# Graph attention layer on one core: source terms by table lookup for half of the block pairs, and rings of eight blocks

## The chip, the cores and the metric

One core of a Trainium2 chip runs the whole program. The metric is device microseconds from the start to the end of one execution; less is better. The granted clock of TensorE is a share of its full 2.4 GHz.

## The reference

`x` has 50000 rows (nodes) of 768 floats, which are 12 heads of 64. 25000 edges, sorted by destination, lead from `src` to `dst`. Per head, with `W_fc`, `W_res` of 64x64 and `attn_l`, `attn_r` of 12x64:

```python
ft = einsum('nhd,ed->nhe', hh, W_fc)
a1 = einsum('nhd,hd->nh', ft, attn_l)
a2 = einsum('nhd,hd->nh', ft, attn_r)
e = leaky_relu(a1[src] + a2[dst], 0.2)
ee = exp(e - segment_max(e, dst)[dst])
alpha = ee / segment_sum(ee, dst)[dst]
agg = segment_sum(alpha[:, :, None] * ft[src], dst)
res = einsum('nhd,ed->nhe', hh, W_res)
out = layernorm(x + relu(res + agg))
```

`a1` are the source terms: 12 numbers for each node. Nodes without an edge have `agg` = 0.

## The kernel before

The program has a short setup and two stages, each a block in which the five engines run their own instruction lists and wait for each other by semaphores. A block ends when all engines have ended theirs.

**Setup** (lines 75 to 136). The weights are loaded, transposed on TensorE, and copied by VectorE into block-diagonal 128x128 tiles: `w_res` (two heads of `W_res` transposed; lines 127 and 128) and `w_agg`. `u_att` holds, for each 128-wide chunk of a row, the two columns that turn a chunk into its heads' attention terms, padded to 32 columns (line 135, 24 single-column copies). GpSimd clears these tiles first.

**Node stage** (lines 139 to 346). It computes `layernorm(x + relu(res))` for all nodes as if none had an edge, in 196 groups of 256 rows, each two tiles of 128 rows (`j` = 0, 1), so 392 tiles. Six groups are in flight (`S` = 6). Per tile TensorE transposes six chunks into PSUM (line 241), ScalarE copies them to `xT` (line 266), and TensorE multiplies each chunk by `w_res` (line 230); in 32-bit floats one such product is two passes, so 12 passes a tile. The projection of a tile comes after the transposes of the next one. It may start when the projection two tiles back was used (`proj_used`). VectorE adds the clipped projection to x and sums the rows in one instruction (line 283); GpSimd turns the sum into a mean (line 341), ScalarE sums squares (line 258), GpSimd the rstd (lines 331 and 334), VectorE normalises (line 318), two groups later. SP alone issues the transfers: the load of a group when its slot is free, then the store of the group six back (lines 201 and 205).

**Edge stage** (lines 349 to 902). The edges are cut into 196 blocks of 128, worked on in 98 pairs; segments that cross blocks are joined in three further short steps on 4 and 1 blocks ("levels" above 0). Each buffer is a ring of `R` = 6 blocks, three pairs (`RPAIR`). For each block GpSimd gathers the destination rows of x (`xd`) and the source rows (`xs`) by index (line 536), and scatters the finished rows to the output (line 557). TensorE transposes both (`turn_dst`, line 592; `turn_src`, line 600) through one PSUM tile, `turned`, and ScalarE copies them out (`xdT`, line 713; `xsT`, line 719). The scores of a pair are matmuls of `u_att` with `xdT` and with `xsT` (`score_part`, line 632). VectorE takes the leaky relu and two scans for the segments' maxima (`soft_top`), ScalarE the exponentials (line 745), TensorE turns the weights (lines 661 and 663) and sums denominators (line 670), VectorE multiplies the source rows by their shares (`weigh`, line 793: `y`), TensorE sums them by node (line 582), ScalarE copies the sums (line 708), and TensorE projects the node's row and its sums (lines 616 and 623). VectorE adds up (line 769) and the layernorm follows (lines 729, 864, 566, 871, 874, 757). Above level 0 the source terms come out of a small DRAM tensor, and `score_pair` adds them with a matmul by the identity (line 650).

The order on each engine is written out by hand in its `step`: TensorE works on one pair's sums and projection (`now`), on the scores of the next (`soon`) and on the transposes of the one after (`later`), interleaved. GpSimd's step issues, in order: the second xd gather of the pair two ahead, the two scatters of the pair two back, the first xs gather of the pair three ahead, the rstd of the pair one back, and the first xd and second xs gathers of the pair three ahead. Before a gather it waits for the slot: `res_set` for xd (VectorE's line 769), `y_set` for xs. VectorE copies the indices of the pair four ahead (line 898) near the end of its step. TensorE's list is written out in full; the other engines run a loop of `RPAIR` pairs with the first and last pairs written out.

Of the kernel before, what the change touches and what calls it, by code (L numbers as in the profile page):

```python
# [13 lines left out]
H, D = 12, 64  # L14
F = H * D
P = 128
C = F // P
M2 = 96 + H // 2
# [8 lines left out]
def gnn_program(nc, x, W_fc, attn_l, attn_r, W_res, cols, rows, out, LEVELS):  # L27
# [11 lines left out]

    apart_rows = nc.dram_tensor("apart_rows", [NBLK, P], fp32).ap()  # L40

    ctx = ExitStack()
    with ctx:
# [20 lines left out]
        w_res = sb("w_res", [P, P])  # L64
        w_agg = sb("w_agg", [P, P])
# [11 lines left out]
        with nc.Block() as block:  # L77
# [8 lines left out]
            def _(pool):  # L86
# [3 lines left out]
                nc.gpsimd.memset(w_agg[:], 0.0).then_inc(s_const, 1)  # L90
                nc.gpsimd.memset(u_att[:], 0.0).then_inc(s_const, 1)
                pool.wait_ge(s_const, 5)
# [9 lines left out]
            def _(pe):  # L102
                pe.wait_ge(s_const, 6)
# [16 lines left out]
            def _(dve):  # L120
# [3 lines left out]
                dve.wait_ge(s_const, 6)  # L124
# [3 lines left out]
                nc.vector.tensor_copy(w_res[D:P, D:P], fc_res[D:P, :]).then_inc(s_wset, 1)  # L128
                dve.wait_ge(s_u, 1)
                for c in range(C):  # L130
                    for i in range(2):
                        h, half_rows = 2 * c + i, slice(i * D, (i + 1) * D)
                        at = 2 * (c % 3) + i
                        for m in range(2):
                            nc.vector.tensor_copy(u_att[half_rows, m, c, at:at + 1],
                                                  ups[half_rows, m * H + h:m * H + h + 1]).then_inc(s_uc, 1)


        with ExitStack() as phase:
            def buf(name, shape, dt=fp32):  # L140
# [6 lines left out]
            part = buf("part", [P, S, 2, 1])  # L147
# [6 lines left out]
            xT_ready, xT_copied, proj_ready, proj_used = (sem(n) for n in  # L154
                ("xT_ready", "xT_copied", "proj_ready", "proj_used"))
# [38 lines left out]
            with nc.Block() as block:  # L194
                @block.sync
                def _(sp):
                    def store(lap, s):
# [3 lines left out]
                        sp.dma_start(dram_rows(out, lap, s, F)[p0:P], res[p0:P, s]).then_inc(stored[s], 16)  # L201

# [9 lines left out]
                    def flush():  # L212
# [5 lines left out]
                        for i in range(S):  # L218
                            sp.wait_ge(stored[i], 16 * (-(-(NG - i) // S)))
# [56 lines left out]
                def _(dve):  # L276
                    def step(lap, s):
                        for j in range(2):
                            t = 2 * s + j
                            dve.wait_ge(proj_ready, 2 * S * lap + t + 1)  # L280
                            if j == 0:
                                wait(dve, stored[s], 16 * lap)
                            nc.vector.scalar_tensor_tensor(  # L283
                                out=res[:, s, j, :], in0=proj_ps(t), scalar=0.0, in1=xin[:, s, j, :],
# [662 lines left out]
```

## Time and profile before

| | |
|---|---|
| median of three runs | 2038.17 us |
| lowest and highest | 2031.27, 2042.53 us |
| profiled execution | 2044.51 us, span 2042.7 us |
| granted clock, mean | 0.986 |
| busy share of the span: TensorE, ScalarE, VectorE, GpSimd | 95%, 72%, 71%, 55% |
| DMA queue of SP, of GpSimd: share of 16 engines | 42.8%, 32.9% |

All durations below come from the one profiled execution. PE is TensorE's matmul and PEld its weight load, which overlaps it; DVE is VectorE, ACT ScalarE, POOL GpSimd. `L230` is a line of the kernel. The busy time of PE counts the pipelined tail of each matmul, so the distance between two starts says more than a duration. An idle time is put down to what ended it.

### The profile page before, as it was taken

What the parts mean: (1) busy time and instruction counts of PE and PEld (TensorE: products, weight loads), DVE (VectorE), ACT (ScalarE), POOL (GpSimd) and SP (SyncE); (2) the same over time, 40 slices, a digit from 0 to 9 for tenths busy, and PEclk for the clock granted to TensorE, in tenths of its full rate; (3) what the DMA queues carried; (4) which work ended last, traced back from release to release, by engine and by line L of the source; (5) the groups of instructions that cost most, each with busy time, mean ns of one, the idle gap of its engine ahead of it and who ended that gap; (6) DMA issues with size and microseconds to landing.
All of it is one profiled execution on the core that took longest, in us unless ns stands there. A gap on an engine that the chain in (4) does not pass through costs nothing. (4 is left out here: it accounts for less than half of the span.)

```text
span 2042.7 us, 96677 instructions
## 1 busy us (share of the span) xinstructions
PE 1934.0 (95%) x36512; PEld 1835.8 (90%) x36512; DVE 1444.0 (71%) x4233; ACT 1476.6 (72%) x2383; POOL 1119.7 (55%) x1500
## 2 busy tenths in 40 slices
PE   6999999999999996899999999999999999999995
PEld 6999999999999996788888888898898888888894
DVE  5777777777777776476676666676676667766773
ACT  5888888888888886466666666666666666666663
POOL 2444444444444444466666665676676656666662
PEclk9999999999999998899999999999999999999998
DMA  6999999999999997556666666676676667767751
GB/s 245 389 394 395 392 395 394 396 394 392 394 396 390 397 395 292 167 158 170 174 188 183 194 188 188 192 206 189 197 214 199 200 189 207 210 195 211 213 163 46
DMA packets 138548, 535.71 MB, mean 262 GB/s; under 512 B 23449, under 2 KB 51771, under 8 KB 138290
## 3 DMA queue, kind: packets, MB, share of 16 engines
q1 hardware_dynamic: 90290, 323.01, 42.8%
q0 software_dynamic: 48000, 208.62, 32.9%
q8 instruction: 241, 3.95, 0.8%
q14 instruction: 17, 0.14, 0.0%
HBM read 325.37 MB, written 232.78 MB: 273 GB/s over the span
## 5 line engine op out<-in xcount | busy, mean ns | idle before, releaser
L230 PE MATMUL psum<-w_res,xT 128*128 128x128 f32 x4704 | 590.2, 275 | 2.1 <-DVE res L283 2.0
L230 PEld LDWEIGHTS psum<-w_res,xT 128*128 128x128 f32 x4704 | 557.0, 192 | 2.6 <-issue 2.2
L283 DVE SCALAR_TENSOR_TENSOR res<-psum,xin 128x768 f32<-128x768 f32 x392 | 375.4, 958 | 180.5 <-PE psum L230 180.5
L258 ACT ACTIVATE junk<-res,negmean 128x768 f32<-128x768 f32 x392 | 367.3, 937 | 90.1 <-POOL negmean L341 89.9
L341 POOL TENSOR_SCALAR negmean<-part 128x1 f32<-128x1 f32 x392 | 184.1, 470 | 412.0 <-DVE res L283 412.0
L536 POOL DMA_INDIRECT xd<-in_x_dram,idx x201 | 239.1, 1190 | 294.1 <-DVE res L769 257.0
L241 PE MATMUL psum<-ident,xin 128*128 128x128 f32 x2352 | 322.0, 273 | 8.6 <-DMA xin<-in_x_dram 8.6
L769 DVE SCALAR_TENSOR_TENSOR res<-psum,xd 128x384 f32<-128x384 f32 x402 | 208.2, 555 | 166.5 <-PE psum L623 165.7
L582 PE MATMUL psum<-same,y 128*128 128x128 f32 x2412 | 311.5, 279 | 7.9 <-issue 4.7
L266 ACT COPY xT<-psum 128x768 f32<-128x768 f32 x392 | 311.8, 795 | 9.1 <-PE psum L241 8.0
L582 PEld LDWEIGHTS psum<-same,y 128*128 128x128 f32 x2412 | 290.6, 195 | 9.3 <-issue 5.8
L708 ACT COPY aggT<-psum 128x768 f32<-128x768 f32 x201 | 160.8, 800 | 165.5 <-PE psum L582 164.8
L241 PEld LDWEIGHTS psum<-ident,xin 128*128 128x128 f32 x2352 | 271.5, 142 | 8.7 <-DMA xin<-in_x_dram 8.7
L536 POOL DMA_INDIRECT xs<-in_x_dram,idx x196 | 237.7, 1213 | 70.2 <-issue 47.6
L719 ACT COPY xsT<-psum 128x768 f32<-128x768 f32 x196 | 156.7, 799 | 159.8 <-PE psum L600 154.7
L318 DVE TENSOR_SCALAR res<-res,negmean,rstd 128x768 f32<-128x768 f32 x392 | 265.1, 677 | 2.0 <-POOL rstd L334 2.0
L557 POOL DMA_INDIRECT out_dram<-res,out_idx x201 | 208.6, 1038 | 75.2 <-issue 64.4
L623 PE MATMUL psum<-w_agg,aggT 64*64 64x64 f32 x9648 | 208.6, 221 | 30.7 <-issue 30.1
L623 PEld LDWEIGHTS psum<-w_agg,aggT 64*64 64x64 f32 x9648 | 183.5, 135 | 36.3 <-issue 34.3
L713 ACT COPY xdT<-psum 128x768 f32<-128x768 f32 x201 | 159.6, 794 | 72.9 <-PE psum L592 72.9
L793 DVE TENSOR_TENSOR y<-xs,alpha 128x768 f32<-128x768 f32 x201 | 192.4, 957 | 22.0 <-issue 10.7
L592 PE MATMUL psum<-ident,xd 128*128 128x128 f32 x1206 | 175.0, 282 | 20.7 <-DMA xd<-in_x_dram,idx 19.6
(88 smaller groups left out, 2583.6 us busy)
## 6 DMA issues: line engine op xcount, KB each, us to landing
xin<-in_x_dram SPq DMA_DIRECT2D x196, 768.0 KB, 7.4
out_dram<-res SPq DMA_DIRECT2D x195, 768.0 KB, 6.0
dst_row<-in_dst_rows_dram SPq DMA_DIRECT2D x100, 128.0 KB
apart<-apart_rows SPq DMA_DIRECT2D x402, 3.0 KB
xd<-in_x_dram,idx POOLq DMA_INDIRECT x201, 4.4
out_dram<-res,out_idx POOLq DMA_INDIRECT x201, 3.9
passed_terms<-wmd SPq DMA_DIRECT2D x200, 0.2 KB
xs<-in_x_dram,idx POOLq DMA_INDIRECT x196
```

The source lines that it names most:

```text
L230: last = nc.tensor.matmul(ps[:, c * P:(c + 1) * P], xT[:, t % 2, c * P:(c + 1) * P], w_res[:], start=True, stop=True)
L241: last = nc.tensor.transpose(xT_ps(t)[:, c * P:(c + 1) * P], xin[:, s, j, c * P:(c + 1) * P], ident[:])
L258: nc.scalar.activation(junk[:, j, :], res[:, s, j, :], ACT.Square, bias=negmean[:, s, j, :], accum_out=ssq[:, s, j, :]).then_inc(ssq_ready, 1)
L266: nc.scalar.copy(xT[:, t % 2, :], xT_ps(t)).then_inc(xT_copied, 1)
L283: nc.vector.scalar_tensor_tensor(out=res[:, s, j, :], in0=proj_ps(t), scalar=0.0, in1=xin[:, s, j, :], op0=ALU.max, op1=ALU.add, accum_out ...
L318: nc.vector.tensor_scalar(res[:, s, j, :], res[:, s, j, :], negmean[:, s, j, :], rstd[:, s, j, :], ALU.add, ALU.mult).then_inc(out_ready, 1)
L536: nc.gpsimd.indirect_dma_start(out=dest, out_offset=None, in_=x, in_offset=bass.IndirectOffsetOnAxis(ap=idx[:, e.s, k:k + 1], axis=0), bou ...
L557: nc.gpsimd.indirect_dma_start(out=out, out_offset=bass.IndirectOffsetOnAxis(ap=out_idx[:, e.s:e.s + 1], axis=0), in_=res2[:, e.s, :], in_ ...
L582: last = nc.tensor.matmul(zT[:, c * P:(c + 1) * P], y[:, b.i, c * P:(c + 1) * P], same[:, b.s, :], start=True, stop=True)
L623: last = nc.tensor.matmul(proj[to, i, c, :], aggT[at, b.i, c * P + D * j:c * P + D * j + D], w_agg[at, at], start=False, stop=(c == C - 1))
L769: last = nc.vector.scalar_tensor_tensor(out=res2[:, b.s, :].rearrange("p (c i e) -> p i c e", c=C, i=2)[:, i], in0=proj[:, i], scalar=0.0, ...
L793: nc.vector.tensor_tensor(y[:, b.i, :].rearrange("p (h d) -> p h d", d=D), xs[:, b.s, :].rearrange("p (h d) -> p h d", d=D), alpha[:, b.s ...
```

## The change

The node stage also writes a table in DRAM, `source_terms`, of 12 floats for each node: the stationary chunk is now multiplied by `w_node`, which is `w_res` with two more columns for the chunk's two heads (130 columns, `PAIR`). VectorE copies these 12 columns to SBUF and adds up in two halves, as the projection now lies in two parts of PSUM; SP stores them after the rows. In the edge stage every second pair of level 0 is "looked up": GpSimd gathers its source terms from the table by the source index, TensorE adds them to the scores by the identity, and the transposes of its source rows, their copies and the matmuls on them are left out. All rings have eight blocks, four pairs. GpSimd's step now issues both xd gathers of the pair three ahead, the scatters, the rstd, both xs gathers and, for a looked-up pair, the two gathers from the table. VectorE copies indices before the normalisation.

The diff, cut (`...` marks what is left out; waits on renumbered counts among it):

```diff
+PAIR = 2 * D + 2
...
+    table = nc.dram_tensor("source_terms", [N, H], fp32).ap()
...
+        w_node = sb("w_node", [P, C, PAIR])
...
+                nc.gpsimd.memset(w_node[:], 0.0).then_inc(s_const, 1)
...
+                for c in range(C):
+                    nc.vector.tensor_copy(w_node[0:D, c, 0:D], res_fc[0:D, :]).then_inc(s_wset, 1)
+                    nc.vector.tensor_copy(w_node[D:P, c, D:2 * D], fc_res[D:P, :]).then_inc(s_wset, 1)
                 dve.wait_ge(s_u, 1)
                 for c in range(C):
                     for i in range(2):
                         h, half_rows = 2 * c + i, slice(i * D, (i + 1) * D)
                         at = 2 * (c % 3) + i
+                        nc.vector.tensor_copy(w_node[half_rows, c, 2 * D + i:2 * D + i + 1], ups[half_rows, h:h + 1]
+                                              ).then_inc(s_uc, 1)
...
-            part = buf("part", [P, S, 2, 1])
+            part = buf("part", [P, S, 2, 2])
+            terms = buf("terms", [P, S, 2, H])
...
-                return psum[:, at:at + F]
+                return psum[:, at:at + 1024].rearrange("p (b w) -> p b w", b=2)[:, :, 0:3 * PAIR].rearrange(
+                    "p b (c w) -> p b c w", w=PAIR)
...
                         sp.dma_start(dram_rows(out, lap, s, F)[p0:P], res[p0:P, s]).then_inc(stored[s], 16)
+                        sp.dma_start(dram_rows(table, lap, s, H)[p0:P], terms[p0:P, s]).then_inc(stored[s], 16)
...
                         wait(pe, proj_used, 2 * S * lap + t - 1)
+                        wait(pe, terms_used, 2 * S * lap + t - 1)
                         ps = proj_ps(t)
                         for c in range(C):
-                            last = nc.tensor.matmul(ps[:, c * P:(c + 1) * P], xT[:, t % 2, c * P:(c + 1) * P],
-                                                    w_res[:], start=True, stop=True)
+                            last = nc.tensor.matmul(ps[:, c // 3, c % 3, :], xT[:, t % 2, c * P:(c + 1) * P],
+                                                    w_node[:, c, :], start=True, stop=True)
...
-                            nc.vector.scalar_tensor_tensor(
-                                out=res[:, s, j, :], in0=proj_ps(t), scalar=0.0, in1=xin[:, s, j, :],
-                                op0=ALU.max, op1=ALU.add, accum_out=part[:, s, j, :]).then_inc(proj_used, 1)
+                            ps = proj_ps(t)
+                            nc.vector.tensor_copy(terms[:, s, j, :].rearrange("p (b c w) -> p b c w", b=2, c=3),
+                                                  ps[:, :, :, 2 * D:PAIR]).then_inc(terms_used, 1)
+                            for b in range(2):
+                                cut = slice(b * (F // 2), (b + 1) * (F // 2))
+                                last = nc.vector.scalar_tensor_tensor(
+                                    out=res[:, s, j, cut].rearrange("p (c w) -> p c w", c=3),
+                                    in0=ps[:, b, :, 0:2 * D], scalar=0.0,
+                                    in1=xin[:, s, j, cut].rearrange("p (c w) -> p c w", c=3),
+                                    op0=ALU.max, op1=ALU.add, accum_out=part[:, s, j, b:b + 1])
+                            last.then_inc(proj_used, 1)
...
-            R = 6
+            R = 8
...
+                    self.looked_up = self.level == 0 and self.k % 2 == 0
...
+                    def gather(e, dest, k, done, source=x):
...
                     def step(pair):
-                        if (b := pair(2)) and b.w > 1:
-                            take_dst(b.blks[1])
+                        if b := pair(3):
+                            hold(pool, idx_set, b.p + 1)
+                            for e in b.blks:
+                                take_dst(e)
...
-                        if b := pair(3):
-                            hold(pool, idx_set, b.p + 1)
-                            take_src(b.blks[0])
...
                         if b := pair(3):
-                            take_dst(b.blks[0])
-                            if b.w > 1:
-                                take_src(b.blks[1])
+                            for e in b.blks:
+                                take_src(e)
+                            if b.looked_up:
+                                for e in b.blks:
+                                    hold(pool, score_done, e.p - RPAIR + 1)
+                                    gather(e, edge_terms[:, e.s, 0:H], 0, terms_in, table)
...
                     def turn_src(b):
+                        if b.looked_up:
+                            return
...
                             score_part(b, 1, xdT, lambda e: e.s)
-                            pe.wait_ge(xsT_set, b.blks[-1].n + 1)
+                        if not b.level and not b.looked_up:
+                            pe.wait_ge(xsT_set, b.blks[-1].turned + 1)
                             last = score_part(b, 0, xsT, lambda e: e.i)
                         else:
                             for e in b.blks:
-                                pe.wait_ge(terms_in[e.s], 16 * ((e.n - LEVELS[0]) // R + 1))
+                                pe.wait_ge(terms_in[e.s], 16 * reads_of_terms(e.n))
...
-                                        ident[:], start=True, stop=True)
+                                        ident[:], start=bool(b.level), stop=True)
...
                     def take_src(b):
+                        if b.looked_up:
+                            return
...
                             take_weights(soon)
+                        if b := pair(4):
+                            nc.vector.tensor_copy(idx[:, b.slots, :], all_cols[:, b.pick(), :]).then_inc(idx_set, 1)
                         if before:
                             normalise(before)
...
                             weigh(soon.blks[0])
-                        if b := pair(4):
-                            nc.vector.tensor_copy(idx[:, b.slots, :], all_cols[:, b.pick(), :]).then_inc(idx_set, 1)
```

## Rows read from the trace of the kernel before

**Rows 1.** Busy us (instructions) of PE, PEld, DVE, ACT, POOL; clock, DMA share, GB/s, by stretch.

```profile
100.00:600.00 500.00, 500.00 (x4514) 500.00 (x4512) 391.19 (x753) 443.63 (x753) 227.32 (x501) 1.00 1.01 394
...
1200.00:1900.00 700.00, 668.77 (x17257) 613.29 (x17249) 482.19 (x1763) 456.54 (x705) 447.27 (x412) 1.00 0.68 200
```

**Rows 2.** Waits of the node stage, 100 to 600 us: total, times, longest.

```profile
DVE res L283 <- PE psum L230: 109.2, 251, 0.5
ACT junk L258 <- POOL negmean L341: 55.9, 251, 0.3
```

**Rows 3.** Timeline of the node stage: start, us, engine, line, operation [idle before].

```profile
501.02 0.96 DVE L283 SCALAR_TENSOR_TENSOR res<-psum,xin 128x768 f32<-128x768 f32 x1 [0.53 <-PE psum L230]
...
501.38 1.50 PE L230 MATMUL psum<-w_res,xT 128*128 128x128 f32 x12
...
501.90 0.68 DVE L318 TENSOR_SCALAR res<-res,negmean,rstd 128x768 f32<-128x768 f32 x1
...
502.72 0.82 PE L241 MATMUL psum<-ident,xin 128*128 128x128 f32 x6
...
503.37 1.50 PE L230 MATMUL psum<-w_res,xT 128*128 128x128 f32 x12
```

**Rows 4.** Groups of the edge stage, 1200 to 1900 us: busy, mean ns | idle before.

```profile
L536 POOL DMA_INDIRECT xs<-in_x_dram,idx x118 | 143.0, 1212 | 36.0 <-issue 28.7 <-DVE var L864 7.3
L536 POOL DMA_INDIRECT xd<-in_x_dram,idx x117 | 140.3, 1199 | 179.4 <-DVE res L769 156.5 <-issue 16.1 <-DVE y L793 6.8
...
L557 POOL DMA_INDIRECT out_dram<-res,out_idx x118 | 121.9, 1033 | 35.9 <-issue 35.9
...
L566 POOL TENSOR_TENSOR rstd<-var,half 128x2 f32<-128x2 f32 x59 | 43.1, 730 | 1.6
...
L871 DVE TENSOR_TENSOR shift<-negmean,rstd 128x1 f32<-128x1 f32 x59 | 9.2, 156 | 16.7 <-POOL rstd L566 16.0
```

**Rows 5.** Timeline of the setup, VectorE.

```profile
6.34 0.23 DVE L128 COPY w_res<-psum 64x64 f32<-64x64 f32 x1
6.60 3.06 DVE L135 COPY u_att<-psum 64x1 f32<-64x1 f32 x24
```

**Rows 6.** Timeline of the edge stage, VectorE.

```profile
1511.88 0.55 DVE L769 SCALAR_TENSOR_TENSOR res<-psum,xd 128x384 f32<-128x384 f32 x1
...
1512.36 0.08 DVE L769 DVE_READ_ACCUMULATOR res<-psum,xd 128x1 f32 x1
1512.36 0.17 DVE L778 COPY passed_sums<-aggT 128x12 f32 x1
```

**Rows 7.** DMA packets in the fill, 13 to 23 us, and the node stage, 100 to 600.

```profile
DMA packets 783, 4.22 MB, mean 422 GB/s; under 512 B 90, under 2 KB 90, under 8 KB 783
...
DMA packets 36072, 197.03 MB, mean 394 GB/s; under 512 B 4006, under 2 KB 4006, under 8 KB 36072
```

**Rows 8.** DMA queue of SP in the edge stage, 1200 to 1900 us: packets, MB, share.

```profile
q1 hardware_dynamic: 19588, 8.49, 7.3%
```

**Rows 9.** Timeline of the edge stage and of the first step behind it, TensorE and VectorE.

```profile
1510.88 0.64 PEld L600 LDWEIGHTS psum<-ident,xs 128*128 128x128 f32 x6
...
1511.48 1.42 PEld L582 LDWEIGHTS psum<-same,y 128*128 128x128 f32 x12
...
1513.59 0.68 PEld L632 LDWEIGHTS psum<-xsT,u_att 128*32 128x32 f32 x24
...
1514.47 0.64 PEld L592 LDWEIGHTS psum<-ident,xd 128*128 128x128 f32 x6 [0.20 <-issue]
...
1521.16 0.96 DVE L793 TENSOR_TENSOR y<-xs,alpha 128x768 f32<-128x768 f32 x1
...
1522.47 1.42 PEld L582 LDWEIGHTS psum<-same,y 128*128 128x128 f32 x12
...
1984.88 0.11 PEld L650 LDWEIGHTS psum<-ident,edge_terms 128*6 128x6 f32 x8
...
1985.21 0.79 PEld L616 LDWEIGHTS psum<-w_res,xdT 64*64 64x64 f32 x48 [0.22 <-issue]
```

More of the change, by code:

```diff
@@ L153, in gnn_program @@
             stored = [sem(f"stored{s}") for s in range(S)]
-            xT_ready, xT_copied, proj_ready, proj_used = (sem(n) for n in
-                ("xT_ready", "xT_copied", "proj_ready", "proj_used"))
+            xT_ready, xT_copied, proj_ready, proj_used, terms_used = (sem(n) for n in
+                ("xT_ready", "xT_copied", "proj_ready", "proj_used", "terms_used"))
             mean_ready, ssq_ready, var_ready, rstd_ready, out_ready = (sem(n) for n in
@@ L281, in step @@
                             if j == 0:
-                                wait(dve, stored[s], 16 * lap)
-                            nc.vector.scalar_tensor_tensor(
-                                out=res[:, s, j, :], in0=proj_ps(t), scalar=0.0, in1=xin[:, s, j, :],
-                                op0=ALU.max, op1=ALU.add, accum_out=part[:, s, j, :]).then_inc(proj_used, 1)
+                                wait(dve, stored[s], 32 * lap)
+                            ps = proj_ps(t)
[9 more added lines that the diff above has]
+                            last.then_inc(proj_used, 1)
                             if s > 1 or not isinstance(lap, int) or lap:
@@ L340, in step @@
                             hold(pool, proj_used, 2 * S * lap + t + 1)
-                            nc.gpsimd.tensor_scalar(negmean[:, s, j, :], part[:, s, j, :], -1.0 / F, None, ALU.mult
-                                                    ).then_inc(mean_ready, 1)
+                            nc.gpsimd.tensor_scalar(negmean[:, s, j, :], part[:, s, j, 0:1], part[:, s, j, 1:2],
+                                                    -1.0 / F, ALU.add, ALU.mult).then_inc(mean_ready, 1)
                         if s or not isinstance(lap, int) or lap:
@@ L434, in __init__ @@
                     self.p = pair.p
+                    self.looked_up = pair.looked_up
+                    self.turned = 2 * pair.half + (0 if pair.looked_up else m)
                 def pick(self):
@@ L446, in __init__ @@
                     self.i = self.k
+                    self.half = (RPAIR // 2) * self.lap + self.k // 2
+                    self.looked_up = self.level == 0 and self.k % 2 == 0
                     self.w = 1 if static and 2 * self.p + 1 >= NBLK else 2
@@ L456, in gnn_program, with reads_of_terms @@
             AHEAD, BEHIND = 4, 3
+            TURNED = 2 * (LEVELS[0] // 4)
+            assert LEVELS[0] % 4 == 0
+            def reads_of_terms(n):
+                return sum(1 for k in range(n % R, n + 1, R) if k >= LEVELS[0] or k // 2 % 2 == 0)
             def needs(level, j):
@@ L533, in take_src @@
                             gather(e, xs[:, e.s, :], 0, xs_in)
-                    def gather(e, dest, k, done):
+                    def gather(e, dest, k, done, source=x):
                         nc.gpsimd.indirect_dma_start(
-                            out=dest, out_offset=None, in_=x,
+                            out=dest, out_offset=None, in_=source,
                             in_offset=bass.IndirectOffsetOnAxis(ap=idx[:, e.s, k:k + 1], axis=0),
@@ L587, in turn_dst @@
                         pe.wait_ge(xd_in[b.s], b.uses)
-                        wait(pe, sums_taken if b.level else xsT_set, b.n - (LEVELS[0] if b.level else 0))
+                        wait(pe, xdT_set, b.n)
+                        wait(pe, xsT_set, TURNED if b.level else b.turned)
                         if b.level:
-                            pe.wait_ge(xsT_set, LEVELS[0])
+                            wait(pe, sums_taken, b.n - LEVELS[0])
                         for c in range(C):
```

10 lines of the change are left out of this document (5 added, 5 removed).

## The prediction

> **What bounds the kernel now.** I read the stretches first, to split the run into its two stages, then the waits of each stage, then one cycle of each in order of time, and the transfers last. A change of 0.5% (10 us) is about what a measurement of this kernel can tell from none.
>
> The run has a node stage (392 tiles of 128 rows, in 196 groups of two) and an edge stage (98 pairs of blocks from the edges, then three short steps that join them). In the node stage TensorE is busy for all of 500 us, and the DMA engines are too, at 394 GB/s; in the edge stage TensorE is busy for 669 of 700 us, while VectorE, ScalarE and GpSimd stand at 482, 457 and 447 us [rows 1]. The reader should see that two resources are full in the node stage. Which of them sets the pace is told by the waits: nothing there waits for a transfer, VectorE waits for TensorE 251 times (109.2/251 = 0.435 us a tile), ScalarE for GpSimd's mean (55.9/251 = 0.22 us) [rows 2]. The cycle itself is without a gap: projection to projection 503.37 - 501.38 = 1.99 us a tile, in which the twelve matmul passes take 502.72 - 501.38 = 1.34 us, 111.7 ns each [rows 3]. So TensorE sets the node stage, with the DMA engines right behind it.
>
> In the edge stage 59 pairs pass in 700 us, 11.86 us each. GpSimd issues all gathers and scatters: its four kinds of work are busy for 143.0 + 140.3 + 121.9 + 43.1 = 448.3 us, with 28.7 + 16.1 + 35.9 = 80.7 us between issues: 529 us, 8.97 us a pair. The rest of its time, 156.5 us or 2.65 us a pair, it waits for VectorE to free a slot of xd [rows 4]. TensorE is the bound here too, and GpSimd is the next.
>
> **The change part by part.** *Setup.* VectorE writes 12 more 64x64 weight copies at 0.23 us (2.8 us) and 12 more single columns at 3.06/24 = 0.13 us (1.5 us) [rows 5]. The first load of x stands behind these copies, so **4.3 us** are added in full. One more clearing on GpSimd lies beside the weight loads, before these copies; were it not covered, it would cost what one such copy costs, 0.2 us.
>
> *Node projection.* The moving side of each of the 12 passes grows from 128 to 130 columns: 111.7 x 2/128 = 1.75 ns each, 21 ns a tile, x 392 = **8.2 us**, all on the path. TensorE waits for one more semaphore a tile. The two waits that stand there today, met in time, leave no gap at all [rows 3], which excludes a price for a third that is met as early; I take nothing.
>
> *Node stage, VectorE.* One 768-wide pass becomes a copy of 12 columns and two 384-wide passes. The wide one takes 501.90 - 501.02 = 0.88 us from start to start [rows 3]; a narrow one 1512.36 - 1511.88 = 0.48 us and a 12-column copy at most 0.17 us [rows 6]. So 0.17 + 0.96 - 0.88 = 0.25 us more in a tile where VectorE waits 0.435 us: hidden, with 0.2 us to spare. The chain through the mean and the square gets 0.25 us later; ScalarE's copy of the next tile has the projection's whole 1.34 us as cover. GpSimd's mean only gains an operand. Cost nothing; if the cover were gone, the third rival's price.
>
> *Node stage, transfers.* Each group also stores 128 rows of 96 bytes to the table. SP issues one more DMA between the store and the next load; loads run five groups ahead, so its own time does not show. Load and store of a group move 1.573 MB; the fill at the start ran at 422 GB/s, so they need 3.73 us of the 3.99 (with the wider matmul 4.03): **0.30 us a group is free** [rows 7]. The extra work is 144 packets with the semaphore writes, 9 for each engine. Below, it costs its bytes (0.03 us); above, the mean packet of the hardware queue in the edge stage, mostly 512-byte reads: 7.3% x 16 x 700/19588 = 41.7 ns [rows 8], 0.375 us. The nearest row is that mixture, of packets five times larger, so I take 0.2 us, hidden; at the upper end 0.075 x 196 = 15 us.
>
> A rule speaks against this part: the Trainium skill, DMA: Bandwidth & Descriptors, Specifications, says that transfers under 512 B do a read-modify-write. By it each of these stores would cost a read and a write, and the free time would be gone; no row of the kernel before prices such a write alone. What it would do to the time is the second rival.
>
> *Edge stage, TensorE.* Of the 98 pairs 49 are looked up. In each, 12 transposes of source rows go: a block's six hold the engine from 1510.88 to 1511.48, 0.60 us, so 2 x 0.60 x 49 = 59 us. The 24 passes of the source score go as well, 1513.59 to 1514.47 = 0.88 us; in their place come 8 short passes, which take 1984.88 to 1985.21 = 0.33 us at the next level, both with the gap behind them [rows 9]. That is 0.55 us, or 0.35 us if the change of tile shape ahead of them costs another 0.20 us gap; I take 0.45, x 49 = 22 us. Together **81 us** off the path.
>
> *What is late next.* The two removed pieces are also cover. At the end of a step, VectorE's product y was ready at 1521.16 + 0.96 = 1522.12, and TensorE took it at 1522.47, after six transposes of 0.60 us; without these it would have stood there for some 0.25 us, and the copy of idx, moved ahead of y, adds 0.17 [rows 6, 9]. In the middle of the step the exponentials lose the same cover. In between, no loss and all of one block's 0.60 us a step; I take 0.3 us, x 49 = **15 us given back** (0 to 30).
>
> *Edge stage, GpSimd.* Two gathers of 48-byte rows are added for each looked-up pair. No row shows such a gather. Below, only the 0.3 us between issues; above, the dearest kind, 1.21 + 28.7/118 = 1.46 us, and the nearest row is that one, since it also writes 128 index-driven descriptors. So 2.9 us: steps alternate between 8.97 and 11.9 us of issuing, 10.4 on average, against TensorE's 11.86 - 0.83 + 0.15 = 11.2. Hidden on average, by a margin of 7%. VectorE waits for GpSimd's rstd already, 16.0/59 = 0.27 us a pair [rows 4]; the new order puts both xd gathers, two scatters and then rstd, as many issues ahead of it as before, but the first xd can go before the step begins.
>
> *Rings of eight, the moved idx copy.* Of all engines only GpSimd waits long in the steady stretch on something that a larger ring frees [rows 4], and none waits for GpSimd there but for the 0.27 us, so the ring by itself moves that wait and no more. Nothing, with -3 to +3 us for the start and the tail, where the order of gathers changes by two places of 1.46 us. ScalarE loses 98 copies that nobody waits for.
>
> **Sum**, against the profiled execution (2044.5 us, span 2042.7): 4.3 + 8.2 - 81 + 15 = -53.5, so 1991. That execution stands 6.3 us above the median of the runs; against the median, 2038.2 - 54 = **1984 us**.
>
> **Rivals.**
> *GpSimd binds every other step.* If its wait at the head of a step does not shrink enough for the long steps to be carried into the short ones, a step with lookups cannot be shorter than 11.9 us, where TensorE wants 11.45: 0.45 x 49 = 22 us, 2006 us. For it: in-order issue and a margin of 7%. Against: 2.65 us of waiting a pair that the larger ring frees.
> *The table's stores bind the node stage (slower).* One mechanism, at the DMA engines during the node stage: each 96-byte write costs a read and a write back. At twice 41.7 ns a packet, 0.75 us a group: (0.75 - 0.30) x 196 = 88 us, less 10 us that the loads' lead absorbs (five groups, 20 us at most): 2062 us. It begins to bind at 0.30 us a group (33 ns a packet) and ends above 2038 beyond 0.30 + (54 + 10)/196 = 0.63 us (70 ns a packet). For it: the engines are full by the busy share. Against: 422 GB/s are possible, and the mean packet, five times larger, is at 42 ns.
> *VectorE binds the node stage.* If instructions don't overlap as their starts show, 0.17 + 2 x (0.55 + 0.08) + 0.68 = 2.11 us a tile [rows 3, 6] against 2.02: 0.09 x 392 = 35 us, 2019 us. The starts speak against it.
> *Nothing is given back.* VectorE is always early and the whole 81 us stay: 1969 us, or 1964 with the larger saving in the score.
>
> **Chances.** The forecast (1972 to 1998) 0.55; GpSimd 0.17; nothing given back 0.10; VectorE 0.06; the table's stores 0.10; gains eaten by a mixture of these, to within 10 us of before, 0.02. Faster by over 0.5% (below 2028) holds the forecast, GpSimd, nothing given back, and most of VectorE: 0.83; within 0.5% the small end of the stores and the mixture: 0.08; slower 0.09. The range takes in the best case and VectorE's: 1958 to 2022.
>
> **What would show it.** In the node stage: 1.99 us between projections becomes 2.01 to 2.02, VectorE's wait falls from 0.435 to about 0.2, and the DMA share stays near 1.0 without TensorE waiting for xin; that wait would prove the second rival. In the edge stage the pair goes from 11.86 to about 11.2 us, half as many transposes of xs, and GpSimd's wait for VectorE falls from 2.65 to about 1 us. If rstd holds VectorE up for over 0.5 us a pair, it was GpSimd. The setup ends 4 us later. The prediction is wrong if the node stage grows by more than 20 us, or the pair shrinks by less than 0.4 us.

## The result and the profile after

The changed kernel takes 2024.4 us (median of 6 runs, 2021.8 to 2027.3), the kernel before beside it 2038.9 us: ratio **0.9925, 95% interval 0.9907 to 0.9943**, 14.5 us less where 54 were forecast. The profiled execution took 2027.3 us, its span is 2025.5 us, 17.2 us under that of before. By landmarks of the two traces these 17.2 us are: setup, up to the first transpose of x, +4.4; node stage, up to its last projection, +2.7; from there to the first pair's score -4.9; the 97 steps from the first pair's score to the last one's -25.3 (1144.0 to 1118.7); and what follows +5.8.

The stretches of after, columns as in [rows 1]:

```profile
100.00:600.00 500.00, 500.00 (x4502) 500.00 (x4502) 428.75 (x1501) 428.16 (x752) 235.24 (x501) 1.00 1.02 396
1200.00:1900.00 700.00, 660.15 (x17235) 597.34 (x17234) 504.53 (x1850) 428.13 (x676) 520.44 (x496) 0.99 0.72 211
```

and the waits of its node stage, 100 to 600 us:

```profile
ACT junk L271 <- POOL negmean L362: 72.1, 251, 0.4
DVE terms L297 <- PE psum L243: 71.3, 250, 0.4
```

The node stage is as full as before. No wait on a load of x appears, VectorE's wait for TensorE goes from 0.435 us a tile [rows 2] to 71.3/250 = 0.285, and 396 GB/s move with the table's stores in them. From projection to projection a tile takes 2.000 us instead of 1.995 (means over this stretch): two more columns cost 5 ns a tile, 0.4 ns a pass, not 1.75.

GpSimd's groups in the edge stage of after, 1200 to 1900 us:

```profile
L566 POOL DMA_INDIRECT xd<-in_x_dram,idx x124 | 139.4, 1124 | 89.2 <-DVE res L807 49.5 <-issue 39.5 <-DVE var L902 0.3
...
L566 POOL DMA_INDIRECT edge_terms<-source_terms,idx x62 | 65.4, 1055 | 18.9 <-issue 18.6 <-DVE res L807 0.3
```

A lookup costs 1.055 + 18.9/62 = 1.36 us of GpSimd, close to the 1.46 taken, and its wait for VectorE falls from 2.65 us a pair [rows 4] to 49.5/62 = 0.80. It still waits, so on average it is not the bound. TensorE's waits, which a reader should compare with next, in the same stretch:

```profile
PE psum L658 <- issue: 17.7, 15, 3.5
PE psum L697 <- issue: 5.8, 12, 2.1
PE psum L697 <- ACT weightT L783: 5.7, 12, 0.6
PE psum L614 <- issue: 3.7, 5, 1.2
```

Line 697 turns the weights, behind the place where the source transposes went: the loss of cover that was forecast is there. But most of the waiting is at line 658, inside a projection, on "issue", that is on nothing that another engine does. Such a stand of TensorE, without another engine's work as its reason, is called a stop here. The timeline of its weight loads shows two:

```profile
1651.17 0.81 PEld L658 LDWEIGHTS psum<-w_agg,aggT 64*64 64x64 f32 x45
1653.28 0.19 PEld L658 LDWEIGHTS psum<-w_agg,aggT 64*64 64x64 f32 x3 [1.29 <-issue]
1653.54 1.42 PEld L614 LDWEIGHTS psum<-same,y 128*128 128x128 f32 x12
1655.07 0.59 PEld L667 LDWEIGHTS psum<-xdT,u_att 128*32 128x32 f32 x24
1655.64 0.22 PEld L686 LDWEIGHTS psum<-ident,edge_terms 128*6 128x6 f32 x8
1656.08 0.64 PEld L625 LDWEIGHTS psum<-ident,xd 128*128 128x128 f32 x6 [0.22 <-issue]
1656.89 0.79 PEld L651 LDWEIGHTS psum<-w_res,xdT 64*64 64x64 f32 x48 [0.17 <-issue]
1657.58 0.47 PEld L658 LDWEIGHTS psum<-w_agg,aggT 64*64 64x64 f32 x24
1659.76 0.44 PEld L658 LDWEIGHTS psum<-w_agg,aggT 64*64 64x64 f32 x24 [1.70 <-issue]
```

A projection of 48 passes is cut after its 45th, another after its 24th, so the stop does not belong to the work. Between the two stand 3 + 12 + 24 + 8 + 6 + 48 + 24 = 125 loads, with as many matmuls; counted with the waits and semaphore instructions that this view leaves out, 256 instructions of TensorE's list. A place in the list is counted here from the first transpose of the edge stage, and of it only the remainder by 256 is given. Of the 43 times that TensorE stood for over 0.45 us in the steady stage of after (the waits at the turned weights left out), 41 are at place 235, give or take one; of before all 52 are at place 236. These places are called the borders of the list, 256 instructions apart. The transfers agree; instructions come in a queue of their own, here in after:

```profile
q8 instruction: 230, 3.77, 0.8%
```

3.77 MB/230 = 16.4 KB a packet, 64 bytes each for 256 instructions. The Trainium skill, Runtime: NRT & Kernel Launch, Instruction fetch mechanics, tells of refills in blocks of 16 KiB, 256 instructions, fetched while the block before is executed, and calls the cost of a crossing "mostly hidden". The size agrees; a fifth of the crossings (43 of about 210) is not hidden here.

The traces also tell how long a stop is. Between two borders of before one such packet starts (221 of 226 times). Where TensorE stood for over 0.7 us at a border, it went on 2.36 us after the packet had started (36 stops of before, deviation 0.13; 2.38 us in 35 of after, deviation 0.25). The packet starts, on average, 2.0 us after the previous border was crossed (after: 2.1; one in ten later than 3.3 and 3.6). So a stop is that delay + 2.36 us - the work of the piece of list between the borders, which in nine of ten cases is 3.4 to 5.8 us. By this sum, with the delay as it is, the faster TensorE runs through 256 instructions, the longer it stands at their end.

Behind the longest stops the clock falls as well. Weight loads of after around one:

```profile
902.04 0.78 PEld L658 LDWEIGHTS psum<-w_agg,aggT 64*64 64x64 f32 x38
906.07 0.50 PEld L658 LDWEIGHTS psum<-w_agg,aggT 64*64 64x64 f32 x10 [3.25 <-issue]
906.68 1.14 PEld L635 LDWEIGHTS psum<-ident,xs 128*128 128x128 f32 x6
907.80 0.23 PEld L697 LDWEIGHTS psum<-ident,weightT 102*128 102x128 f32 x1
908.02 0.23 PEld L699 LDWEIGHTS psum<-ident,top 102*128 102x128 f32 x1
908.19 2.68 PEld L614 LDWEIGHTS psum<-same,y 128*128 128x128 f32 x12
```

and the stretches there (the third figure from the end is the granted clock):

```profile
899.50:902.90 3.40, 3.40 (x125) 2.90 (x124) 3.19 (x12) 2.66 (x5) 2.72 (x3) 1.00 0.72 153
...
906.30:909.70 3.40, 3.40 (x25) 3.28 (x22) 2.38 (x12) 0.80 (x1) 2.65 (x3) 0.50 0.69 183
```

After 3.25 us of standing the granted clock is 0.50 (the 1.2 GHz level), and twelve loads take 2.68 us that took 1.42. Each of the 8 half-clock stretches in the steady steps of after (37.5 us together) begins at a stand of 1.9 us or more: seven at borders, one a wait of 2.4 us for VectorE's y at 1321 us. Before had two (6.8 us). Not every such stand is followed by one.

With consecutive starts of TensorE's matmuls sorted by what lies between them, the 97 steps divide as follows (us; a gap of over 0.45 us counts as standing, and directly behind a projection as the wait at the turned weights; half the time at half clock is counted as the clock's price):

| | before | after | difference | forecast |
|---|---|---|---|---|
| passes, at full clock's pace | 1080.6 | 1007.9 | -72.7 | -81 |
| price of the half clock | 5.8 | 23.8 | +18.0 | 0 |
| wait at the turned weights | 0 | 19.4 | +19.4 | +15 |
| other standing, nine tenths at borders | 57.5 | 67.6 | +10.1 | 0 |
| 97 steps | 1144.0 | 1118.7 | -25.3 | -66 |

A stand of 2.4 us at the turned weights, at 1791 us, ends at a border of the list and is counted in the fourth row; the 21.8 us of two expectations below have it in the third. This execution lies at the upper end of the runs, so its price of the clock is rather high than typical. In the two runs below that have no lookups (the rings alone, and the table written but not read) the fourth row is 59.7 and 59.8 us: the standing does not shrink when TensorE gets less to do, and how far it grows is less sure than the table's one execution has it.

### The profile page after: what moved, and what is told of

Its sections match the earlier page's. It is cut to its first block, busy times and chain, and to the rows that moved or that the text cites. A ratio compares the mean times of both kernels' runs of the same rounds, so it can differ in the third digit from the quotient of the medians.

```text
span 2025.5 us, 95642 instructions
## 1 busy us (share of the span) xinstructions
PE 1884.4 (93%) x35140; PEld 1777.0 (88%) x35140; DVE 1506.7 (74%) x5433; ACT 1376.0 (68%) x2285; POOL 1207.2 (60%) x1599
## 3 DMA queue, kind: packets, MB, share of 16 engines
q8 instruction: 230, 3.77, 0.8%
## 4 chain that ended last, share of the span: by engine, by line
PE 47%; issue 6%; DVE 3%; POOL 1%; ACT 1%; DMA 0%; POOLq 0%; DVEq 0%; ACTq 0%
PE psum L614 13%; PE psum L658 8%; PE psum L651 7%; PE psum L625 6%; PE psum L667 5%; PE psum L635 4%; PE psum L706 2%; PE psum L697 1%; PE psum L686 1%; DVE ahead L850 0%; DVE top L854 0%; PE psum L699 0%; DVE res L807 0%; DVE y L831 0%; POOL xd L566 0%
## 5 line engine op out<-in xcount | busy, mean ns | idle before, releaser
L243 PE MATMUL psum<-w_node,xT 128*128 128x130 f32 x4704 | 592.4, 275 | 2.2 <-DVE res L301 2.2
L243 PEld LDWEIGHTS psum<-w_node,xT 128*128 128x128 f32 x4704 | 558.6, 191 | 2.4 <-issue 2.4
L362 POOL TENSOR_SCALAR negmean<-part 128x1 f32<-128x1 f32 x392 | 203.1, 518 | 405.4 <-DVE res L301 404.3
L301 DVE SCALAR_TENSOR_TENSOR res<-psum,xin 128x384 f32<-128x384 f32 x784 | 402.2, 550 | 0.0
L614 PE MATMUL psum<-same,y 128*128 128x128 f32 x2412 | 323.6, 285 | 10.3 <-DVE y L831 5.5
L566 POOL DMA_INDIRECT xd<-in_x_dram,idx x201 | 226.6, 1128 | 171.4 <-DVE res L807 103.7
L614 PEld LDWEIGHTS psum<-same,y 128*128 128x128 f32 x2412 | 297.0, 198 | 16.4 <-DVE y L831 6.8
L279 ACT COPY xT<-psum 128x768 f32<-128x768 f32 x392 | 305.1, 778 | 8.0 <-PE psum L254 8.0
L566 POOL DMA_INDIRECT xs<-in_x_dram,idx x196 | 221.2, 1129 | 50.0 <-issue 45.7
L658 PE MATMUL psum<-w_agg,aggT 64*64 64x64 f32 x9648 | 217.8, 222 | 33.6 <-issue 32.9
L651 PEld LDWEIGHTS psum<-w_res,xdT 64*64 64x64 f32 x9648 | 161.9, 135 | 40.1 <-issue 39.5
```

Source lines behind the costliest of these rows:

```text
L243: last = nc.tensor.matmul(ps[:, c // 3, c % 3, :], xT[:, t % 2, c * P:(c + 1) * P], w_node[:, c, :], start=True, stop=True)
L279: nc.scalar.copy(xT[:, t % 2, :], xT_ps(t)).then_inc(xT_copied, 1)
L301: last = nc.vector.scalar_tensor_tensor(out=res[:, s, j, cut].rearrange("p (c w) -> p c w", c=3), in0=ps[:, b, :, 0:2 * D], scalar=0.0, in ...
L566: nc.gpsimd.indirect_dma_start(out=dest, out_offset=None, in_=source, in_offset=bass.IndirectOffsetOnAxis(ap=idx[:, e.s, k:k + 1], axis=0) ...
L614: last = nc.tensor.matmul(zT[:, c * P:(c + 1) * P], y[:, b.i, c * P:(c + 1) * P], same[:, b.s, :], start=True, stop=True)
L651: last = nc.tensor.matmul(proj[to, i, c, :], xdT[at, b.s, c * P + D * j:c * P + D * j + D], w_res[at, at], start=(c == 0), stop=False)
```

## Experiments

Ratios are to the kernel before on the same chip; the changed kernel is at 0.9925.

**The cover.** First theory: the gain went into the missing cover at the turned weights.

```diff
-                        if soon:
+                        early = not (later and later.looked_up)
+                        if soon and early:
                             turn_weights(soon)
                         if b:
                             sum_by_node(b)
+                        if soon and not early:
+                            turn_weights(soon)
```

> The changed kernel, with TensorE turning the weights behind the node sum of the second block in those steps that have no source transposes in their middle. Theory (cover lost): in the changed kernel 32 waits of over 0.45 us at that place hold 21.8 us of the edge stage, because the transposes that stood there covered the exponentials. They vanish, some of it comes back at the product y: 2004 us (1998 to 2014). Rival (GpSimd binds every other step): TensorE's order changes nothing, 2020 to 2028.

2028.5 us, 0.9932 (0.9909 to 0.9956): nothing gained. The time is the rival's, but that GpSimd binds is not shown by it: the wait at the turned weights is gone, and TensorE waits one place further on, for VectorE's copy of them:

```profile
PE psum L658 <- issue: 19.7, 20, 2.3
PE psum L706 <- DVE wmd L876: 14.1, 31, 0.6
```

**No lookup, and lookups for all**, with the counts of the semaphores to match.

```diff
-    self.looked_up = self.level == 0 and self.k % 2 == 0
+    self.looked_up = False
```

```diff
-    self.looked_up = self.level == 0 and self.k % 2 == 0
+    self.looked_up = self.level == 0
```

> The changed kernel with no pair looked up: the table is written in the node stage and never read, all source rows are transposed, rings and orders as in the changed kernel. Theory (lookups save TensorE some 70 us net of the new waits, and part of it goes to instruction fetches and the halved clock): the pair goes back to 11.0 us where nothing stalls, 2046 us (2038 to 2054), that is the kernel before plus 7 us of setup and node stage. Rival (GpSimd binds): without the two extra gathers GpSimd is freed by 1.5 us a pair, and the time falls below 2018.

> The changed kernel with every pair of level 0 looked up: no source transposes and no source score at all. Theory: TensorE's list gets shorter by another 0.8 us a pair, but GpSimd now issues eight transfers and one operation in every pair, 8 x 1.35 + 0.75 = 11.5 us, and becomes the bound there: 2020 us (2005 to 2040), with GpSimd's wait for VectorE near nothing. Rival (GpSimd binds already with every second pair): each pair takes as long as the long steps now, over 12 us, 2060 us or more.

Without lookups 1.0049 (1.0026 to 1.0071), 10 us over the kernel before by the ratio where the theory had 7, and not below 2018 as the rival had it. So the lookups by themselves are worth 25 us. With all looked up 1.0331 (1.0292 to 1.0371): my theory of 2005 to 2040 us fell. VectorE waits for GpSimd's rstd, and TensorE for VectorE's y (two views of that run):

```profile
DVE shift L909 <- POOL rstd L595: 146.6, 56, 3.3
```

```profile
PE psum L614 <- DVE y L831: 111.9, 54, 3.0
```

Between 1200 and 1900 us GpSimd itself waits nowhere for over 0.3 us there. So it is the bound in that run, with eight issues in every step; in the change itself it still has its 0.80 us a pair to wait.

**The lookups' own price.** The table gathers of the edge stage are left out (the source terms of the looked-up pairs are missing from the scores).

```diff
-    if b.looked_up:
-        for e in b.blks:
-            hold(pool, score_done, e.p - RPAIR + 1)
-            gather(e, edge_terms[:, e.s, 0:H], 0, terms_in, table)
```

> The changed kernel without the gathers from the table: the source terms of the looked-up pairs are left out (zeros from the clearing are added by the same matmuls), all else as it was. Theory (TensorE is the bound, GpSimd is not): 2020 us (2012 to 2026). Rival (GpSimd binds every other step): 0.45 to 1 us falls off each looked-up pair, 1975 to 2002.

0.9832 (0.9795 to 0.9869), 19 us under the changed kernel: with before's 2038.9 that is 2004.6 us, between the two ranges and nearer the rival's. In the trace the passes are as long as after's (1009.8 us); what is shorter is the clock's price (-14.1), the other standing (-6.8) and the wait at the weights (-1.4). So TensorE's work is the same, and the difference lies in its standing and its clock. That is told from one execution of each, and after's had a high price of the clock.

**The rings alone.** Setup and node stage of before with the new edge stage, no lookups; the edit is against before.

```diff
-            R = 6
+            R = 8
...
+                    self.looked_up = False
```

> Setup and node stage of the kernel before (no table), edge stage of the changed kernel with its rings of eight and its new orders, but no lookup: every block's source rows on TensorE. Theory: the rings and the orders by themselves are worth nothing, and the no-lookup run's loss (1.0049) is the table's making, some 8 to 12 us of setup, node stage and last projection: ratio to the kernel before 0.998 to 1.001 (about 2034 to 2040 us where before has 2038). Rival: the new orders cost the edge stage, ratio 1.003 or more. Second rival: the rings of eight gain by themselves, 0.995 or less.

1.0017 (0.9999 to 1.0035): rings and orders are worth nothing, on the border of a small loss. Between this and the run without lookups lies the table's making, 0.32% or some 6.5 us.

**GpSimd's load made even.**

```diff
+def look_up(e):
+    hold(pool, score_done, e.p - RPAIR + 1)
+    gather(e, edge_terms[:, e.s, 0:H], 0, terms_in, table)
...
+    if (b := pair(2)) and b.looked_up:
+        look_up(b.blks[1])
     if b := pair(3):
         hold(pool, idx_set, b.p + 1)
...
     if b.looked_up:
-        for e in b.blks:
-            hold(pool, score_done, e.p - RPAIR + 1)
-            gather(e, edge_terms[:, e.s, 0:H], 0, terms_in, table)
+        look_up(b.blks[0])
```

> The changed kernel with the second of a pair's two lookups moved to the head of GpSimd's next step, so that it issues seven in each step instead of eight and six; nothing else moves. Theory (the eight issues of one step delay rstd and the xd gathers, which hold VectorE and then TensorE): VectorE's wait for rstd falls from 8 us to under 3 and the time by 6 to 12 us, ratio to before 0.986 to 0.990. Rival (the issues' evenness does not matter; what the lookups cost is the half clock behind long stops, or the missing cover): 0.991 to 0.995.

0.9937 (0.9919 to 0.9956): the rival. VectorE's wait for rstd falls from 10.0 us in the 700 to 6.4, not under 3, and the time does not follow. Making the issues even gained nothing.

**The second block of every pair looked up, the first on TensorE.** As many lookups; turning the first block's source rows stays ahead of turning the weights in each step.

```diff
-    self.looked_up = pair.looked_up
-    self.turned = 2 * pair.half + (0 if pair.looked_up else m)
+    self.looked_up = pair.level == 0 and m == 1
+    self.turned = pair.p + m
...
-    last = score_part(b, 0, xsT, lambda e: e.i)
+    score_part(b, 0, xsT, lambda e: e.i, b.blks[0:1])
```

> The lookup for the second block of every pair of level 0 in place of both blocks of every second pair; the number of lookups is the same. GpSimd then issues seven gathers and scatters in each step instead of eight and six, and turning the first block's source rows still stands ahead of turning the weights in every step. Theory (the gain is lost to the uneven load: the step without that cover, and the step of eight issues): TensorE's wait at the turned weights falls from 21.8 us to under 5, VectorE's wait for rstd under 3, and the time falls by 10 to 20 us against the changed kernel, ratio to before 0.983 to 0.988. Rival (the gain is lost to TensorE's own stops where its list is fetched and to the half clock behind them, wherever the lookups stand): within 4 us of the changed kernel, 0.990 to 0.995, with as many stops over 2 us.

2014.1 us, **0.9871 (0.9848 to 0.9894)**, 11 us under the changed kernel: the fastest here that computes everything. At the turned weights (line 700 in this run) TensorE waits twice, the longer time at a border:

```profile
PE psum L658 <- issue: 23.0, 18, 3.8
PE psum L614 <- DVE y L834: 4.5, 7, 0.9
...
PE psum L700 <- issue: 1.6, 2, 1.3
```

By the table's division its passes take 18.7 us more than after's (1026.6), the wait directly behind a projection is gone (-19.4), the clock's price is 14.2 less, the other standing 2.2 less. One expectation missed: VectorE's wait for rstd rose, from 10.0 us in the 700 to 17.1. Half of my theory held (the wait at the weights), the uneven load did not; how much of the 11 us is the cover and how much the clock, one execution of each does not tell.

**The borders moved.** 128 semaphore increments at the head of TensorE's list.

```diff
+    for _ in range(128):
+        pe.sem_inc(held, 1)
     walk_through(step)
```

> The changed kernel with 128 semaphore increments at the head of TensorE's list for the edge stage, which nothing waits for: every later instruction stands half of 256 places further on in the list, and nothing else changes. Theory (TensorE stops where its list is fetched, in pieces of 256 instructions): in the steady edge stage all stops over 450 ns that no wait explains again share one place modulo 256 of the list, which is now another place of the step's work; the long steps are other steps than in the changed kernel; sum of the stops 60 to 75 us; time within 0.5% of the changed kernel, ratio to before 0.988 to 0.997. Rival (they come from data or waits at those places): the stops stay at the same work and the same steps, and the place modulo 256 moves by 128.

54 of 58 stops now stand at place 107 of the same work, 128 from 235 (75 us together, the end of the expected range), and the five longest (3.2 to 3.7 us) hit other steps of the four-pair cycle. The stops follow the list, not the work. The 97 steps take 1118.7 us again; the time missed its range (0.9996, 0.9979 to 1.0014), since the edge stage, ahead of which the increments stand, starts 11.3 us later.

**Fewer instructions for the same sums.** Both projections of the edge stage in two matmuls a chunk instead of four.

```diff
-    for i, j in QUARTERS:
-        at, to = slice(D * i, D * i + D), slice(D * j, D * j + D)
-        last = nc.tensor.matmul(proj[to, i, c, :], xdT[at, b.s, c * P + D * j:c * P + D * j + D],
+    for i in range(2):
+        at = slice(D * i, D * i + D)
+        last = nc.tensor.matmul(proj[:, i, c, :], xdT[at, b.s, c * P:(c + 1) * P],
                                 w_res[at, at], start=(c == 0), stop=False)
...
```

> The changed kernel with both projections of the edge stage written as two 64-row matmuls a chunk in place of four 64 by 64 quarters: the same sums, with half as many instructions for them, some 382 instead of 574 on TensorE a pair (1.5 instead of 2.24 pieces of 256). How long TensorE takes for them is not known: 12 to 24 passes one after the other of some 80 ns each against 1.08 us now, so -0.1 to +0.9 us for each of the four projections of a pair. Theory (what the change saved on TensorE is eaten by stops at the pieces' borders, where the next piece arrives some 2.35 us after its fetch starts and a piece now runs for only 3.2 to 5.4 us): the stops over 450 ns at that one place modulo 256 fall from 66 us to under 20, none over 2 us. Rival (the stops go with the work or with the gathers, not with the number of instructions): their sum stays over 45 us.

> The same edit in the kernel before, 603 to 411 instructions a pair. Theory: its stops fall from 62 us to under 20 too, and with the stops gone from both kernels the change is worth what its steps save on TensorE: this run less the changed kernel with the same edit gives 45 to 65 us for the change (14.5 us without the edit). Rival (the gain goes elsewhere: cover lost at the weights, GpSimd, the half clock): 10 to 25 us again.

> The kernel with one block of each pair looked up, with the same edit. Theory (cover and fetch are separate losses): again 5 to 15 us under the changed kernel with the edit. Rival (with the fetch out of the way the turned weights' wait closes by itself): within 4 us of it.

The edit itself is slow: a projection takes 0.61 us more ((13.45 - 11.0)/4 against the shortest steps of before). But not one stop at a border is left in the steady stage of either kernel: 256 instructions now last 7.3 to 10 us. A looked-up step of the changed kernel with halves:

```profile
1215.45 0.22 PEld L686 LDWEIGHTS psum<-ident,edge_terms 128*6 128x6 f32 x8
1215.89 0.64 PEld L625 LDWEIGHTS psum<-ident,xd 128*128 128x128 f32 x6 [0.22 <-issue]
1216.70 1.42 PEld L651 LDWEIGHTS psum<-w_res,xdT 64*128 64x128 f32 x24 [0.17 <-issue]
1218.03 1.42 PEld L658 LDWEIGHTS psum<-w_agg,aggT 64*128 64x128 f32 x24
1219.52 0.64 PEld L635 LDWEIGHTS psum<-ident,xs 128*128 128x128 f32 x6
```

The stretch 870 to 1900 us of before, after, before with halves and after with halves, one fence each:

```profile
870.00:1900.00 1030.00, 988.73 (x25581) 906.93 (x25581) 713.39 (x2610) 676.53 (x1044) 662.91 (x609) 1.00 0.66 193
```

```profile
870.00:1900.00 1030.00, 963.89 (x25023) 871.85 (x25024) 733.68 (x2688) 621.98 (x983) 750.86 (x718) 0.98 0.69 200
```

```profile
870.00:1900.00 1030.00, 1030.00 (x15178) 969.38 (x15177) 629.30 (x2299) 594.18 (x919) 574.22 (x538) 1.00 0.57 167
```

```profile
870.00:1900.00 1030.00, 1029.06 (x14916) 958.91 (x14915) 665.48 (x2431) 564.71 (x891) 680.21 (x648) 1.00 0.62 178
```

TensorE stands for 41 us before and 66 us after, for none and 0.9 us with halves. There every step of before takes 13.45 us, those of after 13.01 and 12.33 to 12.50 in turn. The change is then worth 2218.8 - 2151.5 = **67.3 us** (1.0851, 1.0826 to 1.0875, against 1.0526, 1.0499 to 1.0554): above even the 45 to 65 of the theory, and far from the rival's 10 to 25. The one-block version with halves is at 1.0608 (1.0584 to 1.0632), 16 us over the changed kernel with halves, against both expectations: its passes are dearer, and what it wins in the real kernel, the clock's price and the cover, is not there to win.

**Halves without table gathers** (the same terms left out as above):

> The run with the projections in halves, without the table gathers (source terms of the looked-up pairs left out; zeros are added). Without halves, leaving out the gathers took 19 us off the changed kernel. Theory (the gathers cost nothing of their own: they lengthen TensorE's stops at the pieces' borders and what follows them, and with the stops gone there is nothing to lengthen): within 4 us of the changed kernel with halves, ratio to before 1.050 to 1.055, steps of 13.0 and 12.3 us again. Rival (the gathers' issues and packets hold GpSimd, VectorE and TensorE in each step, stops or none): 10 to 20 us faster than it, ratio 1.043 to 1.048.

1.0522 (1.0496 to 1.0548): no difference from 1.0526. The 19 us of the gathers are gone with the stops.

One limit of the halves: they also give the other engines 1.2 to 1.7 us more in each step. That the stops belong to the list is shown by their places and by their move; that the wait at the weights and the gathers' price vanish with halves could be that slack as well as the missing stops.

## Why the prediction missed

- **Direction** came out, clear of the noise: faster, by work taken off TensorE. The time, 2024.4, lies just beyond the end of the range at 2022, and the edge pair shrank by 0.26 us, less than the 0.4 named as the sign of a wrong prediction.
- **The saving on TensorE, 81 us**, was nearly right: 72.7 in the real kernel, 71.6 by the same division with halves. **The step that failed** is the next one, that this saving stands on the path less only the lost cover; TensorE's standing without a wait, and its clock, are no terms of the sum at all. Before's 11.8 us a pair are not all work: its shortest steps take 11.0 us, and standing at the list's borders is in the rest. That standing does not shrink with the work. After's shortest steps are 10.0 and 10.7 us, 10.35 on average, and 11.0 - 0.83 + 0.15 is 10.3; but the mean step lies above them by more than before, by 28 us of standing and half clock (10.1 + 18.0) in the 97 steps.
- **The cover given back, 15 us (0 to 30)**: 19.4, inside its bounds.
- **GpSimd binds every other step**: no. It waits for VectorE 0.80 us a pair, and spreading its issues gained nothing; it binds with twice the lookups.
- **The table's stores**: no. Their packets of 96 bytes took 12 ns each (15984 of them between 100 and 600 us), where this rival had twice 41.7; with the semaphore writes at 9 ns a group's table costs 0.1 us on each DMA engine, inside the free 0.30 and under the 0.2 taken: 396 GB/s, no wait on a load, 2.000 us a tile. The price could have been had before: in the trace of before, SP's stores of 48 bytes in the edge stage took 10 ns a packet. By the rule of the Trainium skill, DMA: Bandwidth & Descriptors, Specifications, each of these stores would be a read and a write; no run here shows that apart, and no such price reaches the path.
- **VectorE in the node stage**: no, 0.285 us of wait is left of 0.435, where 0.2 was forecast.
- **Setup** +4.4 us for 4.3; **node projection** +2.0 for 8.2: the columns were priced in proportion, and cost a quarter of that. That the miss is no larger is luck: these 6 us make up for part of the stops. **Rings and idx copy**: nothing, as taken; the start of the edge stage (-4.9) and the tail (+5.8) each moved by more than the 3 us allowed, nearly cancel, and were not looked into.
- The sign that gave it away was in the trace of before and was not followed: waits of TensorE on "issue" in the middle of a projection (line 623), in steps that recur every third pair (603 instructions a pair, three pairs 7.07 pieces); with 574.5 they recur every fourth (8.98 pieces). TensorE's longest waits of before, 1200 to 1900 us:

```profile
PE psum L623 <- issue: 20.4, 26, 2.3
PE psum L600 <- issue: 4.1, 4, 1.7
PE psum L582 <- issue: 2.3, 5, 0.7
```

What stays open: why a packet of instructions starts so unevenly after the crossing (before: nine of ten times between 0.4 and 3.6 us after it). Where the DMA engines were busiest in the 1.5 us behind it, it started 2.1 us after it, where least, 1.7 (quarters of the crossings of before); that is a weak correlation, and was not tried.

## What to carry to other kernels

Before pricing work that comes off a busy engine, split its time into work and standing: compare the shortest steps with the mean, and look for waits on "issue" inside a group that has no reason to pause. If these lie a fixed number of instructions apart, the engine is limited by its instruction list too, and work taken off it can come back as standing. By the account above, removing short instructions should then be worth more, and removing long ones less, than their time; no run here removed instructions without changing the passes, and the halves, with fewer but dearer ones, were slower. When half of a work is moved away, taking half of each step keeps a cover that taking all of every second step loses.

## What was not expected of the hardware

TensorE's instruction list as a limit: stops at the borders make nine tenths of the 57.5 us of standing before and 67.6 after, and there is none of them when a pair has some 382 or 411 instructions instead of 574 or 603. Half-clock stretches of 3.4 to 6.8 us behind stands of 1.9 us and more: 8 in the steady steps of after, none in the four kernels with halves. Packets of 96 bytes, stored beside 396 GB/s, took 12 ns each. Matmuls of 130 instead of 128 columns cost 0.4 ns more a pass.
